# Decoder block with post-norms: full-height small products, a split context softmax and a moved mix

## What was changed

The residual products become transposes of x (one pass, not two). The mean correction gets 128 rows in place of one: the means of the context and of z are each split into rounded terms, in ScalarE's `split_means` and VectorE's `rest_means` and `split_z_mean`, padded with zeros and turned. The low bias part gets 128 rows in place of 49. The deviation of the second norm is a root on ScalarE, where a power on GpSimd and a product stood. The exponential of the context softmax is split at key 128 and its two sums are added. The right half of the output is written by one VectorE instruction and one DMA, with the FFN pieces in other banks. Routing numbers and rotary factors come with larger loads. The second `add_mix` stands ahead of `choose` and `stat(1, 0)`. The order of TensorE's list is kept.

```diff
@@ loads, out
-            load_w(*range(2, 7))
-            sp.dma_start(turn[:, :], rotary).then_inc(turn_in, 16)
-            load_w(*range(7, 28))
+            load_w(*range(2, 28))
...
-                sp.dma_start(starts_i[:, :], starts).then_inc(route_in, 16)
-                sp.dma_start(route_sb[:, :], route).then_inc(route_in, 16)
-                sp.dma_start(a_raw[:, :, :], lora_a).then_inc(a_in, 16)
+                sp.dma_start(a_all[:, :], lora_a).then_inc(a_in, 16)
...
-            for q in (2, 3):
-                sp.wait_ge(y_set[q], 1)
-                sp.dma_start(out[:, quarter(q)], y[:, quarter(q)]).then_inc(out_done, 16)
+            sp.wait_ge(y_set[1], 1)
+            sp.dma_start(out[:, half(1)], y[:, half(1)]).then_inc(out_done, 16)
@@ TensorE
     last = pe.matmul(ACC[g][0:S, ...], x_t[:, k, :], ident[:, :],
-                     start=f"res{n}" in OPENS and k == GROUP * n, stop=...)
+                     is_transpose=True, start=k == GROUP * n, stop=False)
...
 def turn_means():
     need(prob_steps[1], PROB_KEPT)
+    need(means_zero)
+    need(means_split, 2)
     for c in range(CC):
-        need(ct_steps[c], CT_BACK_SET)
-        last = pe.transpose(MEANS[0:1, c * P:c * P + P], ct_back[:, c:c + 1], ident[:, :])
+        last = pe.transpose(MEANS[:, c * P:c * P + P], ct_means[:, TERMS * c:TERMS * c + P], ident[:, :])
...
 def turn_z_mean():
     need(heads_steps[0], HEADS_REST)
-    need(ln_steps[0], LN_AGGR)
-    pe.transpose(Z_MEAN[0:1, 0:S], ln[0][:, 0:1], ident[0:S, 0:S])
+    need(z_mean_zero)
+    need(z_mean_split, 2)
+    pe.transpose(Z_MEAN[:, 0:S], z_means[:, 0:P], ident[0:S, 0:S])
...
-    last = pe.matmul(CSCORE[0:S, 0:LKE], z_mean_row[:, :], means_row[:, :],
+    last = pe.matmul(CSCORE[0:S, 0:LKE], z_mean_rows[:, :], means_rows[:, :],
...
-    last = pe.matmul(FFN[p], t_both[0:RB, :], b_lo[0:RB, cols], ...)
+    last = pe.matmul(FFN[p], t_both[:, :], b_lo[:, cols], ...)
@@ ScalarE
-    act.activation(cprob[:, 0:LK], CSCORE[0:S, 0:LK], ACT.Exp, ..., accum_out=csum[:, 0:1])
+    for n, keys in enumerate((slice(0, P), slice(P, LK))):
+        act.activation(cprob[:, keys], CSCORE[0:S, keys], ACT.Exp, ..., accum_out=csum[:, n:n + 1])
...
+def split_means():
+    act.wait_ge(means_zero, 1)
+    for c in range(CC):
+        act.wait_ge(ct_steps[c], CT_BACK_SET)
+    act.activation(ct_means terms 0 and 1 (F32R), ct_back, ACT.Copy).then_inc(means_split, 1)
+def keep_deviation():
+    act.wait_ge(ln_steps[1], LN_AGGR)
+    act.activation(deviation[:, RA:RB], ln[1][:, 1:2], ACT.Sqrt, bias=eps_z[:, 0:1])
...
             round_z(1)
+            split_means()
             round_ct(2)
...
             round_z2(1)
+            ready_root()
             round_w(39)
+            keep_deviation()
             round_w(38)
...
-            ready_root()
             spread()
@@ VectorE
+def rest_means():
+    dve.wait_ge(means_split, 1)
+    dve.tensor_tensor(ct_means term 2, ct_back, ct_means term 0, ALU.subtract).then_inc(means_split, 1)
+def split_z_mean():
+    dve.wait_ge(ln_steps[0], LN_AGGR)
+    copy(z_means terms 0 and 2, ln[0][:, 0:1]).then_inc(z_mean_split, 1)
+    dve.wait_ge(z_mean_split, 1)
+    dve.tensor_tensor(z_means term 1, ln[0][:, 0:1], z_means[:, 0:1], ALU.subtract).then_inc(z_mean_split, 1)
...
             measure(0)
             rest_z(1)
+            split_z_mean()
+            rest_means()
             add_residual(33)
...
             add_mix(0)
+            add_mix(1)
             choose()
             stat(1, 0)
-            add_mix(1)
             add_residual(38)
...
-            keep_deviation()
+            scale_eps()
...
-            set_y(2)
-            set_y(3)
+            set_y()
```

More of the change, by code:

```diff
@@ L36 @@
 EPS = 1e-5
+LORA_A = KT * RANKS + NA + 1 + 2
 MASKED = -2.0 ** 31
@@ L70 @@
 LN_AGGR, VAR_SET, RSTD_SET, BACK_SET = 1, 2, 3, 4
-CSCORED, CTOPPED, CSHIFTED, CEXPED, CINVERTED = 1, 2, 3, 4, 5
+TERMS = 3
+CSCORED, CTOPPED, CSHIFTED, CEXPED_0, CEXPED, CSUMMED, CINVERTED = range(1, 8)
 CP_TURNED, CP_ROUNDED, CP_REST = 1, 2, 3
@@ L74, with build @@
 T_DONE, T_KEPT, T_ROUNDED, T_REST = 1, 2, 3, 4
-def build(nc, x_feat, w_all, ctx_tok, ctx_feat, lora_a, lora_b_bias, starts, route, rotary, out):
+def build(nc, x_feat, w_all, ctx_tok, ctx_feat, lora_a, lora_b_bias, out):
     st = ExitStack()
@@ L105, in build @@
         xz_hi, xz_lo, hz_hi, hz_lo = [tile(n, [P, KT, S], F32R) for n in ("xz_hi", "xz_lo", "hz_hi", "hz_lo")]
-        x_t, z1, v_at = tile("x_t", [P, KT, S]), tile("z1", [S, D]), place(4 * D)
+        x_t, z1, v_at = tile("x_t", [P, KT + 1, S]), tile("z1", [S, D]), place(4 * D)
         v_sb, b_hi = at("v_sb", [S, D], v_at), at("b_hi", [P, D], v_at, F32R)
@@ L127, in build @@
         ident = tile("ident", [P, P])
-        turn = tile("turn", [P, S])
+        turn = x_t[:, KT, :]
         ident_r, mask_r = [tile(n, [S, S], F32R) for n in ("ident_r", "mask_r")]
         mask_zeros = tile("mask_zeros", [S, S])
-        a_at, b_at = place(4 * KT * RANKS), place(4 * D)
-        a_raw, a_lo = [at(n, [P, KT, RANKS], a_at, dt) for n, dt in (("a_raw", F32), ("a_lo", F32R))]
-        b_raw, b_lo = [at(n, [RANKS, D], b_at, dt) for n, dt in (("b_raw", F32), ("b_lo", F32R))]
+        a_at, b_at = place(4 * LORA_A), place(4 * D)
+        a_all, a_lo = at("a_raw", [P, LORA_A], a_at), at("a_lo", [P, KT, RANKS], a_at, F32R)
+        a_raw = a_all[:, 0:KT * RANKS].rearrange("p (k r) -> p k r", k=KT)
+        starts_i = a_all[0:RANKS, KT * RANKS:KT * RANKS + NA + 1].bitcast(I32)
+        route_sb = a_all[0:RANKS, KT * RANKS + NA + 1:LORA_A]
+        b_raw, b_lo = at("b_raw", [RANKS, D], b_at), at("b_lo", [P, D], b_at, F32R)
         a_hi = tile("a_hi", [P, KT, RANKS], F32R)
@@ L137, in build @@
         cp_hi, cp_lo = [tile(n, [P, CC, S], F32R) for n in ("cp_hi", "cp_lo")]
-        means_row, z_mean_row = tile("means_row", [1, LKE]), tile("z_mean_row", [1, S])
+        ct_means, z_means = tile("ct_means", [P, TERMS * CC + P]), tile("z_means", [S, TERMS + P])
+        means_rows, z_mean_rows = tile("means_rows", [P, LKE], F32R), tile("z_mean_rows", [P, S], F32R)
         deviation = tile("deviation", [S, RANKS])
@@ L148, in build @@
         minus_half = tile("minus_half", [S, 1])
-        ctop, cshift, csum, cfactor = [tile(n, [S, 1]) for n in ("ctop", "cshift", "csum", "cfactor")]
-        starts_i = tile("starts_i", [RANKS, NA + 1], I32)
+        ctop, cshift, ctotal, cfactor = [tile(n, [S, 1]) for n in ("ctop", "cshift", "ctotal", "cfactor")]
+        csum, eps_z = tile("csum", [S, 2]), tile("eps_z", [S, 1])
         starts_f, ahead = [tile(n, [RANKS, NA + 1]) for n in ("starts_f", "ahead")]
-        route_sb = tile("route_sb", [RANKS, 2])
         count, sel = [tile(n, [RANKS, 1]) for n in ("count", "sel")]
         table, root_table = tile("table", [P, 1]), tile("root_table", [P, 1])
-        bank = [st.enter_context(nc.psum_tensor(f"bank{i}", [P, 512], F32)) for i in range(8)]
+        bank = [st.enter_context(nc.psum_tensor(f"bank{i}", [P, 512], F32)) for i in range(2)]
+        pair = st.enter_context(nc.psum_tensor("bank23", [P, 1024], F32))
+        bank += [pair[:, 0:512], pair[:, 512:1024]]
+        bank += [st.enter_context(nc.psum_tensor(f"bank{i}", [P, 512], F32)) for i in range(4, 8)]
         ACC = [bank[i] for i in (0, 1, 2, 3, 0, 1, 2, 3)]
-        FFN = {"f0": bank[2][0:S, :], "fa": bank[3][0:S, 0:256], "fb": bank[5][0:S, 0:256]}
-        QUARTER = [bank[2][0:S, 0:256], bank[2][0:S, 256:512], FFN["fa"], FFN["fb"]]
+        FFN = {"f0": bank[5][0:S, :], "fa": bank[2][0:S, 0:256], "fb": bank[3][0:S, 0:256]}
+        QUARTER = [bank[5][0:S, 0:256], bank[5][0:S, 256:512], FFN["fa"], FFN["fb"]]
+        RIGHT = pair[0:S, :].rearrange("p (q n) -> p q n", q=2)[:, :, 0:256]
         WARM, KEEP_WARM = bank[7], bank[3]
@@ L170, in build @@
         x_t_in = sems("x_t_in", 2)
-        turn_in, route_in, a_in, b_in, out_done = [sem(n) for n in ("turn_in", "route_in", "a_in", "b_in", "out_done")]
+        a_in, b_in, out_done = [sem(n) for n in ("a_in", "b_in", "out_done")]
         ident_zero, ident_set, mask_zero = sem("ident_zero"), sem("ident_set"), sem("mask_zero")
@@ L182, in build @@
         v_kept, x1_set = sems("v_kept", 2), sems("x1_set", 2)
-        means_turned, means_kept = sem("means_turned"), sem("means_kept")
-        z_mean_turned, z_mean_kept = sem("z_mean_turned"), sem("z_mean_kept")
+        means_zero, means_split, means_turned, means_kept = [sem(n) for n in ("means_zero", "means_split", "means_turned", "means_kept")]
+        z_mean_zero, z_mean_split, z_mean_turned, z_mean_kept = [
+            sem(n) for n in ("z_mean_zero", "z_mean_split", "z_mean_turned", "z_mean_kept")]
         residual_in = sems("residual_in", RING)
-        routed, deviation_kept, eps_set = sem("routed"), sem("deviation_kept"), sem("eps_set")
+        routed, deviation_kept, eps_set, eps_z_set, b_lo_zero = [
```

(124 more changed lines are left out.)

## The computation

```python
x = layernorm(x + attn(x, Wq, Wk, Wv, Wo))        # 16 heads of 64, rotary, causal
a = einsum('bqd,bkd->bqk', x, ctx)                # one head, no weights, no scale
x = layernorm(x + einsum('bqk,bkd->bqd', softmax(a), ctx))
y = x @ weight.T + bias + where(use_lora, (x @ A[b].T) @ B[b].T, 0)
x = layernorm(x + y)
```

## Baseline

| | before |
|---|---|
| median of 3 runs | 108.13 us |
| lowest | 108.06 us |
| span of the profiled execution, slowest core | 105.1 us |
| all cores | 103.8 to 105.1 us |
| TensorE busy | 93.9 us (89%) |
| VectorE busy | 74.8 us (71%) |
| ScalarE busy | 58.9 us (56%) |
| HBM read | 25.13 MB |
| chain that ended last | PE 74%, DMA 11%, DVE 4% |

### Its profile

The page is one execution under the profiler, slowest core; times in us unless marked ns, Lnnn a source line. Parts: engine busy times, 40 slices in busy tenths (PEclk is TensorE's granted clock), DMA queues, the critical chain, the costliest instruction groups (busy, mean ns, idle before and its releaser), DMA issues.

```text
span 105.1 us, 1360 instructions; the slowest of 8 cores (103.8 to 105.1 us)
## 1 busy us (share of the span) xinstructions
PE 93.9 (89%) x479; PEld 63.9 (61%) x479; DVE 74.8 (71%) x120; ACT 58.9 (56%) x114; POOL 5.8 (6%) x14
## 2 busy tenths in 40 slices
PE   4989686999999999999999999999999799999600
PEld 2423224555657765777586777789677679885400
DVE  1200317546899666999799899799798999896540
ACT  5200016035459858264996996987969879800030
POOL 5000000000000000000000000002000009300000
PEclk9999999999999999999999999999999999999955
DMA  2989999999999999999999999999997000000023
GB/s 51 209 261 310 295 313 320 352 362 299 352 338 343 326 337 345 299 316 318 287 334 302 342 325 318 355 335 267 282 408 278 8 0 0 0 6 0 0 69 106
DMA packets 7686, 25.67 MB, mean 244 GB/s; under 512 B 1136, under 2 KB 1616, under 8 KB 7680
## 3 DMA queue, kind: packets, MB, share of 16 engines
q1 hardware_dynamic: 7552, 25.36, 75.0%
q10 hardware_dynamic: 128, 0.23, 0.7%
HBM read 25.13 MB, written 0.46 MB: 243 GB/s over the span
## 4 chain that ended last, share of the span: by engine, by line
PE 74%; DMA 11%; DVE 4%; SPq 3%; ACT 2%; issue 1%; DVEq 0%
PE bank L303 19%; DMA w_raw<-w_all 11%; PE bank L482 11%; PE bank L315 10%; PE bank L326 10%; PE bank L406 4%; PE bank L343 3%; SPq L235 3%; PE bank L453 2%; PE bank L435 2%; PE bank L363 2%; PE bank L381 2%; PE bank L336 2%; PE bank L371 2%; DVE z L968 1%; PE bank L494 1%
## 5 line engine op out<-in xcount | busy, mean ns | idle before, releaser
L854 DVE TENSOR_TENSOR w_lo<-w_raw,w_hi 128x1024 fp32r<-128x1024 f32 x30 | 35.9, 1218 | 4.2 <-ACT w_hi L654 4.1
L654 ACT ACTIVATE w_hi<-w_raw 128x1024 fp32r<-128x1024 f32 x22 | 22.5, 1051 | 18.4 <-DMA w_raw<-w_all 17.6
L326 PE MATMUL bank<-w_raw,x_t 128*112 128x512 f32 x40 | 18.7, 597 | 1.5 <-DMA w_raw<-w_all 1.5
L303 PE MATMUL bank<-w_hi,xz_hi 128*112 128x512 f32 x28 | 11.6, 413 | 1.4 <-ACT w_hi L654 1.3
L326 PEld LDWEIGHTS bank<-w_raw,x_t 128*112 128x112 f32 x40 | 6.7, 176 | 9.8 <-issue 8.2
L303 PE MATMUL bank<-w_hi,xz_lo 128*112 128x512 f32 x28 | 11.0, 395 | 0.0
L315 PE MATMUL bank<-w_lo,xz_hi 128*112 128x512 f32 x28 | 9.7, 444 | 0.0
L1140 POOL TENSOR_TENSOR ln<-ln,minus_half 112x1 f32<-112x1 f32 x2 | 4.3, 2140 | 83.4 <-DVE ln L936 83.4
L303 PEld LDWEIGHTS bank<-w_hi,xz_hi 128*112 128x112 f32 x28 | 4.9, 174 | 4.1 <-issue 2.2
L315 PEld LDWEIGHTS bank<-w_lo,xz_hi 128*112 128x112 f32 x28 | 4.8, 175 | 3.0 <-issue 1.5
L515 PE MATMUL bank<-warm 128*128 128x512 f32 x8 | 5.1, 800 | 1.5 <-DVE warm L1032 1.5
(11 more groups left out here) (137 smaller groups left out, 160.9 us busy)
## 6 DMA issues: line engine op xcount, KB each, us to landing
w_raw<-w_all SPq DMA_DIRECT2D x40, 512.0 KB, 14.4
ct<-ctx_tok SPq DMA_DIRECT2D x3, 512.0 KB, 16.1
cf_raw<-ctx_feat SPq DMA_DIRECT2D x2, 752.0 KB, 14.4
x_t<-x_feat SPq DMA_DIRECT2D x2, 224.0 KB, 5.7
a_raw<-lora_a SPq DMA_DIRECT2D x1, 256.0 KB, 18.3
b_raw<-lora_b_bias SPq DMA_DIRECT2D x1, 256.0 KB, 19.0
out<-y SPq DMA_DIRECT2D x2, 112.0 KB, 2.7
out<-y ACTq DMA_DIRECT2D x1, 224.0 KB, 2.5
```

Source lines behind the costliest of these rows:

```text
L303: last = pe.matmul(ACC[g][0:S, :], a[:, KK * ck + kk, :], w_hi[c % RING][:, kk, :], start=(name in OPENS and kk == 0 and a is hi), stop=(n ...
L326: last = pe.matmul(ACC[g][0:S, :], x_t[:, KK * ck + kk, :], w_raw[c % RING][:, kk, :], start=(name in OPENS and kk == 0), stop=(name in CL ...
L654: return act.activation(to, frm, ACT.Copy)
L854: return dve.tensor_tensor(to, a, b.bitcast(F32), ALU.subtract)
```

## Expected

From 17 to 99 us the chain of waits was taken as almost only TensorE, in program order. Terms -0.5 + 1.6 + 1.0 - 0.6 - 0.1 gave +1.4 us, rounded down to 1.1: 109.2 us, range 107.5 to 110.8.

## Timing with the edit

Change in run time: +1.6%.

| | before | after |
|---|---|---|
| median | 108.09 us | 109.58 us (4 runs, 109.23 to 110.3) |
| ratio | | 1.016, 95% interval 1.010 to 1.022 |
| spans of the cores in the profiled execution | 103.8 to 105.1 us | 105.4 to 106.9 us |
| TensorE busy, slowest core | 93.9 us, 479 matmul records | 93.6 us, 470 records |
| chain, slowest core | PE 74%, DMA 11% | PE 51%, DMA 28% |

Every ratio here leaves out executions in which one die ran slow or whose time lies over 1.5% above the kernel's fastest.

What follows compares the result with a forecast made beforehand.

Steps and rivals of the forecast that it cites:

- The wait for the means: At the turn of the context means, TensorE waits for a late VectorE subtraction, until about 73.6 us: 1.9 us of stall.
- The low half behind the moved mix: Routing and a statistic now precede VectorE's low half: mix gains 0.25 us, low half 1.4 us later, 1.0 us net loss.
- The mean correction in one pass: On TensorE, the correction falls from 0.81 us at one row in two passes to about 0.2 us, saving 0.6 us.
- The delay of the exponential by 0.3 us: ScalarE's two weight roundings slide behind the kept mean and delay the context softmax's exponential by 0.3 us.
- the split softmax: The context softmax in two parts gains nothing, since the warm-keeping products cover it.
- The residual, 0.5 us of the saved 0.85 at the end: Two residuals as one-pass transposes save TensorE 0.85 us; some 0.5 us reaches the end, VectorE being nearly full.
- Full-height bias products, 0.6 us: On TensorE, 49-row bias products take about 0.2 us more each than full-height ones; padding saves some 0.6 us in all.
- The right half in one piece, 0.1 us: Writing the right half of the output in one piece saves 0.1 us.

## Review

### Why the prediction was right, and where its steps missed

The forecast was 109.2 us within 107.5 to 110.8; the measured median is 109.58 us, 1.6% over the kernel before (1.010 to 1.022). The main cause is two new waits of TensorE for VectorE, both made by where the work stands in the lists and not by its amount; the low clock that can follow the first of them comes on top. With the turn of the context means moved behind eight score products that were ready, the second mix put back behind the routing and the statistic, and every other part of the change kept, the kernel took 106.81 us (ratio to the kernel before 0.984, 0.977 to 0.991). Either move alone gave 108.03 and 108.37 us (ratios 1.000 and 1.002).

- **The wait for the means**, forecast at 1.9 us because TensorE would need a subtraction that VectorE does late: right. It measured 1.73 to 2.24 us, 2.02 us on the slowest core. The subtraction that TensorE waited for takes 0.16 us; what stood ahead of it in VectorE's list made the wait. The Trainium skill, "TensorE: Matmul & The Clock Gate", section "Architectural detail", says that VectorE and ScalarE take their instructions strictly first in, first out, and that TensorE can only pull weight loads ahead of running matmuls. The trace agrees: eight ready score products stood behind the waiting turn and none was started; with the turn moved behind them they ran in that time.
- **The low half behind the moved mix**, forecast at 1.0 us net: right. VectorE waited 1.32 us for the mix and did the routing and the statistic afterwards, so the stretch from the last mix product to the low half grew from 2.20 to 3.56 us, and the next stretch gave 0.25 us of it back, 1.1 us net. With the mix back in its place it is 2.20 us again. Putting it back gave only 0.8 us, though, because a wait appeared that the forecast did not have: TensorE stood 0.3 us for a weight chunk that ScalarE rounds behind the 1.28 us load of its root table, which the change had moved forward.
- **The mean correction in one pass**, forecast at 0.6 us: right for the product itself. The stretch from the correction to the first mix product went from 3.56 to 2.88 us. But the new correction as a whole brought nothing: with both moves made it took 8.74 us from the first context score to the first mix product, 8.69 us before. The turned means of 128 rows and a wait of 0.3 us for ScalarE's copy of them took the 0.6 us back.
- **The delay of the exponential by 0.3 us**: it came and cost nothing, so as a term of the sum it was wrong. On a core at high clock the exponential started at 77.33 us, some 0.5 us after its shift was ready (0.03 us before the change), but TensorE ran its warm-keeping products until about 78 us, and from the first turn of the probabilities to the first mix product it took 0.66 us, 0.61 us before. That the split softmax gains next to nothing fits the same rows; no run had the rest of the change without it.
- **The residual, 0.5 us of the saved 0.85 at the end**: wrong, it was nothing. With this part alone in the kernel before, the time was 108.02 us against 107.67 (ratio 1.003, 0.999 to 1.006), though each residual fell from 0.88 to 0.44 us. The DMA engines are busy without a break until 80 us; on the slowest core ScalarE and VectorE waited 2.1 and 1.9 us for weights that the kernel before did not wait for there, and the context load, asked for 0.6 us earlier, landed 1.2 us later. The forecast looked at VectorE's idle time and not at the loads behind it. That earlier requests bring nothing is what the time shows; how much of the later landing comes from the edit and how much from that one execution stays open.
- **Full-height bias products, 0.6 us**: too small. From the first bias product to the end of the last statistic it went from 4.29 to 3.21 us, 1.08 us. Not only the 49-row products were slow: a 128-row one between two of them took 0.37 us at 256 columns and takes 0.28 us now. No run padded these products alone, and in the same stretch the FFN pieces changed their banks, so the share of the padding is read from the rows and not tested.
- **The right half in one piece, 0.1 us**: too small. From the last statistic to the end of the core it went from 5.69 to 5.28 us, 0.4 us, again without a run of its own.
- **Not foreseen: the clock.** In the profiled execution five of eight cores ran some 3 to 4 us at the lower level behind the first wait and were 1.6 us longer from the first context score to their end than the three others (38.6 against 37.0 us). With eight throw-away products inside of the wait, no core fell in the profiled execution (over all profiles none of the 40 cores idle for at most 0.9 us fell, and seven of the 24 with the whole wait did), and the time was 108.50 us (ratio 1.001, 0.997 to 1.005), though the waits were all kept.

So on a core at high clock, from the first context score to the end, the waits cost 1.8 us (36.99 less the 35.15 us of the kernel with both moves), the rest of the change gave back 0.9 us against the 36.05 of before, and the low clock added 1.6 us where it fell. At high clock the change thus costs 0.9 us; the forecast's terms summed to 1.4 us and were rounded down to 1.1 for slack that it could not name. The mechanism of the two waits was right, but that the total came out close to the measured 1.5 us is in part luck: the missing 0.5 us of the residual and the clock on one side stood against 0.8 us more from the bias and the tail, and 0.3 us less from the exponential, on the other. How much of the 1.5 us in the metric is the clock stays open: a second measurement of the same kernel gave the ratio 1.015 (1.004 to 1.026) with one core of eight at low clock in its profile, and the slowest core was not that one; there late context loads, which ScalarE waited for during 1.6 us, came on top of the waits.

### What to carry to other kernels

Where every engine runs a fixed list, price a new small operation by its place: look up what stands ahead of it on its own engine, and which ready work of the waiting engine it blocks. An instruction moved forward into an engine's wait does not fill that wait; it pushes the useful work behind it out of the time that was free. And before counting a saved pass, look whether the loads that feed the next stage could come earlier; here the queues were full and 0.85 us of saved TensorE time was worth nothing. When a wait is repaired, read the trace again: the longer wait can have hidden a shorter one, as that for the weights behind the root table.

### What the runs showed of the hardware

- About 2 us without work in a stream that is otherwise full can bring TensorE's clock from 2.4 to 1.2 GHz, on some cores and not on others: five of eight in one execution of the changed kernel, one of eight in another, one of eight with the mix put back, none of eight with the gap partly filled. In the three profiled executions that have the whole wait, none of the 13 cores whose TensorE was idle for 1.72 to 1.78 us fell, and seven of the 11 with 1.86 to 2.25 us did. On the slowest core the clock read 0.50 of full speed from 75 to 77 us and was back at 1.00 by 77.6 us. The Trainium skill, "TensorE: Matmul & The Clock Gate", section "HAM oscillation — how this bites in real kernels", tells of matmul loops in which a wait of about 3 to 5 us for a DMA sends the array back to the cold clock, so that the next tile starts cold. The trace shows the same after one single wait, and after a shorter one: 1.86 us on core 4 of the changed kernel.
- Products of 49 rows among products of 128 rows took longer, and so did a neighbour of 128 rows: at 256 columns 0.37 us each, against 0.28 us for each when all had 128 rows, on all eight cores. The stretch with the six bias products and the FFN products among them became 1.08 us shorter; no run tested this alone.
- A transpose of a float32 tile took one matmul record where the product with the identity took two: 0.44 us against 0.88 for four 128-column blocks.
